# Numerator of two of four quarters moved from VectorE to GpSimd, with VectorE's work in another order

### What is the reference?

```python
# x, ctx: (64, 256, 1024) f32
def step(carry, kv_t):                        # wkv: a scan over 256 steps, per channel
    p, q, o = carry
    kt, vt = kv_t
    no = jnp.maximum(o, u + kt)
    A = jnp.exp(o - no)
    E = jnp.exp(u + kt - no)
    y = (A * p + E * vt) / (A * q + E)
    no2 = jnp.maximum(w + o, kt)
    A2 = jnp.exp(w + o - no2)
    E2 = jnp.exp(kt - no2)
    return ((A2 * p + E2 * vt, A2 * q + E2, no2), y)
...
x = x + wkv(w, u, k=layernorm(x), v=ctx)
...
h = layernorm(x)                              # per token
out = h @ W.T                                 # 1024 x 1024
logits = h @ gate_w.T                         # 8 experts, top 2, softmax
lora = jnp.einsum('etr,eor->to', hw, B)       # rank 16, weighted by the top 2
x = x + out + lora
```

### What was edited?

In quarters 0 and 2 the scan of the key-values writes the past sums to a new SBUF tile `past_sb` and VectorE makes no `num`. GpSimd multiplies `ekv` by `rho` into `num` right behind `ekv`, and adds `past_sb` at the head of `quotient`. Quarters 1 and 3 keep VectorE's `num`. VectorE's order within a quarter is also another: `low_hw` behind the past sums, keys and values turned apart with other work between, one of the two evacuations a quarter earlier, and residuals and low halves of x at other places. The three functions cut here hold the same instructions as the lines that they replace.

```diff
@@ -148,6 +148,7 @@
         num = sb("num", [P, 2, 2, T])
+        past_sb = sb("past_sb", [P, 2, T])
@@ -353,13 +354,29 @@
                 wait(pool, S["ek_ready"], n)
                 wait(pool, S["v_turned"], n)
                 wait(pool, S["y_turned"], b.ago(1).count(4, 0))
-                wait(pool, S["num_ready"], b.count(2 * PAIRS, 2 * (q - 1)))
+                if i:
+                    wait(pool, S["num_ready"], b.count(PAIRS, q - 1))
+                else:
+                    wait(pool, S["p_ready"], b.count(2 * PAIRS, 2 * (q - 1)))
                 nc.gpsimd.tensor_tensor(ekv[:, i], ek[:, i], v_t[:, i], ALU.mult).then_inc(S["ekv_ready"], 1)
                 nc.gpsimd.tensor_copy(y_t[:, b.slot(2), 2 * q:2 * q + 2, 0:1], v_t[:, i, :, 0:1]).then_inc(S["y_first"], 1)
+                if not i:
+                    wait(pool, S["ekv_ready"], n)
+                    nc.gpsimd.tensor_tensor(num[:, 0, :, 1:T], ekv[:, 0, :, 1:T],
+                                            rho[:, 2 * q:2 * q + 2].unsqueeze(2).to_broadcast([P, 2, T - 1]),
+                                            ALU.mult).then_inc(S["share_ready"], 1)
 
             def quotient(b, q):
 
-                wait(pool, S["num_ready"], b.count(2 * PAIRS, 2 * (q + 1)))
+                if q % 2:
+                    wait(pool, S["num_ready"], b.count(PAIRS, q + 1))
+                else:
+                    half = b.count(PAIRS // 2, q // 2 + 1)
+                    wait(pool, S["share_ready"], half)
+                    wait(pool, S["p_ready"], b.count(2 * PAIRS, 2 * (q + 1)))
+                    nc.gpsimd.tensor_tensor(num[:, 0, :, 1:T], num[:, 0, :, 1:T], past_sb[:, :, 1:T],
+                                            ALU.add).then_inc(S["num_added"], 1)
+                    wait(pool, S["num_added"], half)
                 wait(pool, S["r_ready"], b.count(PAIRS, q + 1))
                 nc.gpsimd.tensor_tensor(y_t[:, b.slot(2), 2 * q:2 * q + 2, 1:T], num[:, q % 2, :, 1:T], den[:, q % 2, :, 1:T],
                                         ALU.mult).then_inc(S["y_ready"], 1)
@@ -687,12 +704,15 @@
                                     src[:, b.slot(2), :, 2 * q * Q:2 * q * Q + 2 * Q].rearrange("p g (c i) -> p c g i", c=2)
                                     ).then_inc(done, 1)
 
-            def turn_in(b, q):
+            def turn_keys(b, q):
 
                 if q == 0:
                     wait(dve, e_moved[b.slot(2)], b.count_of_slot(MOVED, MOVED))
                 wait(dve, S["ek_ready"], b.count(PAIRS, q - 1))
                 turn(e_t, e_quad, b, q, S["e_turned"])
+
+            def turn_values(b, q):
+
                 if q == 0:
                     wait(dve, ctx_loaded[b.slot(2)], b.count_of_slot(16 * QUADS, 16 * QUADS))
                 wait(dve, S["ekv_ready"], b.count(PAIRS, q - 1))
@@ -757,6 +777,26 @@
+                    def expert_numbers():
...
+                    def mix_row():
...
+                    def scaled_row():
...
                     if q == 0 and s.ago(3).real:
-                        evacuate(s.ago(3), 1, 0)
                         evacuate(s.ago(3), 1, 1)
                     if q == 2 and ffn.real:
-                        evacuate(ffn, 0, 0)
                         evacuate(ffn, 0, 1)
                     if route:
                         wait(dve, S["hw_ready"], ffn.count(2, j))
@@ -788,43 +826,40 @@
                         top_there()
                     if route:
                         nc.vector.max_index(top_i[:, :], top[:, :], hl_ps[:, ER:AG]).then_inc(S["index_ready"], 1)
+                    if s.real:
+                        wait(dve, S["ekv_ready"], n)
+                        if o == 0:
+                            wait(dve, S["num_added"], s.count(PAIRS // 2, j))
+                        sums(p_ps if o else past_sb, ekv, q, S["p_ready"], expert_numbers)
+                    else:
+                        expert_numbers()
                     if o == 1 and ffn.real:
                         low_hw(ffn, j)
-                    if s.real:
-                        wait(dve, S["ekv_ready"], n)
-                        sums(p_ps, ekv, q, S["p_ready"])
-                    if route:
-                        wait(dve, S["index_ready"], ffn.count(2, j + 1))
-                        nc.vector.tensor_copy(rt[:, 0:2], top_i[:, 0:2]).then_inc(S["number_ready"], 1)
-                    if s.real:
+                    if s.real and o == 1:
                         wait(dve, S["p_ready"], s.count(2 * PAIRS, 2 * (q + 1)))
-                        with_present(num, ekv, p_ps, q, S["num_ready"], second_weight)
-                    else:
-                        second_weight()
-                    if route:
-                        wait(dve, S["second_ready"], ffn.count(2, j + 1))
-                        nc.vector.scalar_tensor_tensor(mix[:, :], expert_ps, rt[:, 0:1], w_second[:, :], ALU.is_equal,
-                                                       ALU.add).then_inc(S["mixed"], 1)
-                        wait(dve, S["mixed"], ffn.count(2, j + 1))
-                        wait(dve, S["first_ready"], ffn.count(2, j + 1))
-                        nc.vector.scalar_tensor_tensor(hw[:, :].rearrange("p (e r) -> p e r", e=NE),
-                                                       hl_ps[:, 0:ER].rearrange("p (e r) -> p e r", e=NE), rt[:, 5:6],
-                                                       mix[:, :].unsqueeze(2).to_broadcast([P, NE, R]),
-                                                       ALU.mult, ALU.mult).then_inc(S["hw_ready"], 1)
+                        with_present(num, ekv, p_ps, q, S["num_ready"])
+                    second_weight()
                     coming = (s, q + 1) if q < PAIRS - 1 else (s.ago(-1), 0)
-                    if coming[0].real and q != 1:
-                        turn_in(*coming)
+                    if q == 1 and s.ago(1).real:
+                        residual(s.ago(1), 0, 0)
+                        residual(s.ago(1), 0, 1)
+                    if q == 3 and s.ago(1).real:
+                        low_x(s.ago(1), 0, 0)
+                        low_x(s.ago(1), 0, 1)
+                    if coming[0].real:
+                        turn_keys(*coming)
+                    mix_row()
+                    if o == 1 and ffn.real:
+                        evacuate(ffn, j, 0)
+                    if coming[0].real:
+                        turn_values(*coming)
+                    scaled_row()
                     if q == 0 and ffn.real:
                         low_x(ffn, 1, 0)
                         low_x(ffn, 1, 1)
-                    if q in (1, 2) and s.ago(1).real:
-                        residual(s.ago(1), q - 1, 0)
-                        residual(s.ago(1), q - 1, 1)
-                    if coming[0].real and q == 1:
-                        turn_in(*coming)
-                    if q == 3 and s.ago(1).real:
-                        low_x(s.ago(1), 0, 0)
-                        low_x(s.ago(1), 0, 1)
+                    if q == 2 and s.ago(1).real:
+                        residual(s.ago(1), 1, 0)
+                        residual(s.ago(1), 1, 1)
 
             steps(dve, step)
 
```

More of the change, by code:

```diff
@@ L213, in wkv_ffn @@
             ln1_step exp_ready e_turned v_turned ek_ready ekv_ready q_ready p_ready
-            den_ready num_ready log_ready r_ready y_first y_ready y_turned x1_ready ln2_step xn_ready
+            den_ready share_ready num_added num_ready log_ready r_ready y_first y_ready y_turned x1_ready ln2_step xn_ready
             x_turned hi_ready lo_ready hl_ready top_ready index_ready number_ready top_scaled e2_ready log_sum first_ready second_ready mixed
@@ L758, in top_there @@
                             wait(dve, S["top_ready"], ffn.count(2, j + 1))
+                    def expert_numbers():
+                        if route:
+                            wait(dve, S["index_ready"], ffn.count(2, j + 1))
+                            nc.vector.tensor_copy(rt[:, 0:2], top_i[:, 0:2]).then_inc(S["number_ready"], 1)
+                    def mix_row():
+                        if route:
+                            wait(dve, S["second_ready"], ffn.count(2, j + 1))
+                            nc.vector.scalar_tensor_tensor(mix[:, :], expert_ps, rt[:, 0:1], w_second[:, :], ALU.is_equal,
+                                                           ALU.add).then_inc(S["mixed"], 1)
+                    def scaled_row():
+                        if route:
+                            wait(dve, S["mixed"], ffn.count(2, j + 1))
+                            wait(dve, S["first_ready"], ffn.count(2, j + 1))
+                            nc.vector.scalar_tensor_tensor(hw[:, :].rearrange("p (e r) -> p e r", e=NE),
+                                                           hl_ps[:, 0:ER].rearrange("p (e r) -> p e r", e=NE), rt[:, 5:6],
+                                                           mix[:, :].unsqueeze(2).to_broadcast([P, NE, R]),
```

(1 more changed line is left out.)

### What did one profiled run look like?

One profiled execution on the slowest core, in us unless ns is written; L12 is line 12 of the kernel. 1 busy time (PEld: TensorE's weight loads), 2 busy tenths in 40 slices (PEclk: granted clock), 3 DMA queues, 4 the chain that ended last, 5 costly groups with the idle time before them and its releaser, 6 DMA issues.

```text
span 2159.8 us, 42820 instructions
## 1 busy us (share of the span) xinstructions
PE 1957.1 (91%) x12250; PEld 1130.0 (52%) x12250; DVE 2023.5 (94%) x4664; ACT 1636.9 (76%) x3481; POOL 1008.2 (47%) x1032
## 2 busy tenths in 40 slices
PE   1399999999999999999999999999999999999999
PEld 1255555555555555555555555555555555555555
DVE  5889999999999999999999999999999999999993
ACT  3677787877877877787787788787787787778762
POOL 1444544454444544544544454445444454454440
PEclk9599999999999999999999999999999999999999
DMA  8334445445445445445445444544544544544511
GB/s 195 99 97 140 115 137 145 119 129 149 112 133 150 117 127 147 121 126 144 132 118 141 136 118 137 145 119 130 147 114 132 150 117 127 146 124 124 143 59 40
DMA packets 198217, 275.31 MB, mean 127 GB/s; under 512 B 33048, under 2 KB 164120, under 8 KB 198048
## 3 DMA queue, kind: packets, MB, share of 16 engines
q1 hardware_dynamic: 198048, 273.82, 46.5%
HBM read 139.50 MB, written 67.11 MB: 96 GB/s over the span
## 4 chain that ended last, share of the span: by engine, by line
DVE 49%; PE 22%; issue 15%; ACT 8%; SPq 3%; DMA 1%; DVEq 1%; ACTq 0%; POOL 0%; POOLq 0%
DVE p_ps L707 10%; DVE q_ps L707 7%; DVE xb L732 6%; DVE e_t L686 5%; DVE v_t L686 5%; DVE den L717 5%; PE out_ps L570 5%; PE out_ps L571 5%; PE out_ps L572 5%; ACT e_nat L419 3%; DVE x_parts L738 3%; PE yx_ps L546 3%; DVE num L717 3%; DVE xb L724 2%; PE hl_ps L554 2%
## 5 line engine op out<-in xcount | busy, mean ns | idle before, releaser
L570 PE MATMUL out_ps<-w_hi,x_parts 128*128 128x512 f16 x2048 | 777.3, 380 | 38.7 <-DVE xb L724 38.7
L571 PE MATMUL out_ps<-w_lo,x_parts 128*128 128x512 f16 x2048 | 776.6, 379 | 0.0
L572 PE MATMUL out_ps<-w_hi,x_parts 128*128 128x512 f16 x2048 | 776.4, 379 | 0.0
L352 POOL TENSOR_TENSOR ek<-e_t,grow 128x512 f32<-128x512 f32 x256 | 325.4, 1271 | 750.5 <-DVE e_t L686 750.5
L364 POOL TENSOR_TENSOR y_t<-num,den 128x510 f32<-128x510 f32 x256 | 324.7, 1268 | 292.6 <-ACT den L448 292.4
L357 POOL TENSOR_TENSOR ekv<-ek,v_t 128x512 f32<-128x512 f32 x256 | 326.5, 1275 | 22.2 <-POOL ek L352 3.3
L707 DVE TENSOR_TENSOR_SCAN q_ps<-own_ps,ek 128x255 f32<-128x255 f32 x512 | 324.4, 679 | 4.8 <-PE hl_ps L556 2.5
L572 PEld LDWEIGHTS out_ps<-w_hi,x_parts 128*128 128x128 f16 x2048 | 200.5, 98 | 242.0 <-issue 0.6
L707 DVE TENSOR_TENSOR_SCAN p_ps<-own_ps,ekv 128x255 f32<-128x255 f32 x512 | 322.8, 676 | 0.0
L570 PEld LDWEIGHTS out_ps<-w_hi,x_parts 128*128 128x128 f16 x2048 | 200.3, 98 | 211.2 <-DVE xb L724 49.5
L465 ACT ACTIVATE x_parts<-yx_ps 128x512 f16<-128x512 f32 x256 | 152.6, 596 | 203.4 <-PE yx_ps L546 203.4
(11 more groups left out here) (118 smaller groups left out, 3257.8 us busy)
## 6 DMA issues: line engine op xcount, KB each, us to landing
xb<-in_x_dram SPq DMA_DIRECT2D x128, 512.0 KB, 5.0
ctx_sb<-in_ctx_dram SPq DMA_DIRECT2D x256, 256.0 KB, 5.5
e_quad<-e_nat SPq DMA_DIRECT2D x1024, 64.0 KB, 2.0
out_dram<-xb SPq DMA_DIRECT2D x128, 512.0 KB, 2.9
xb<-in_L_ffn_W_dram SPq DMA_DIRECT2D x1, 2048.0 KB, 9.6
xn<-in_L_ffn_W_dram SPq DMA_DIRECT2D x1, 1024.0 KB, 5.9
x_parts<-in_L_ffn_W_dram SPq DMA_DIRECT2D x1, 1024.0 KB, 9.7
y_t<-in_L_ffn_A_dram SPq DMA_DIRECT2D x1, 512.0 KB
```

What stands on the lines that cost most here:

```text
L352: nc.gpsimd.tensor_tensor(ek[:, i], e_t[:, i], grow[:, 2 * q:2 * q + 2, :], ALU.mult).then_inc(S["ek_ready"], 1)
L570: nc.tensor.matmul(out_ps[o][:, :], x_hi[:, j, k, :], w_hi[:, k, at], start=(k == 0), stop=False)
L571: nc.tensor.matmul(out_ps[o][:, :], x_hi[:, j, k, :], w_lo[:, k, at], start=False, stop=False)
L572: nc.tensor.matmul(out_ps[o][:, :], x_lo[:, j, k, :], w_hi[:, k, at], start=False, stop=False)
```

### What were the times without the change?

| | before |
|---|---|
| median of 3 runs | 2160.23 us (2159.28 to 2161.72) |
| profiled execution, time | 2161.58 us |
| its span in the profile | 2159.8 us |
| TensorE (PE) busy | 1957.1 us, 91% |
| VectorE (DVE) busy | 2023.5 us, 94% |
| ScalarE (ACT) busy | 1636.9 us, 76% |
| GpSimd (POOL) busy | 1008.2 us, 47% |
| chain that ended last | DVE 49%, PE 22%, issue 15%, ACT 8% |

### Faster or slower?

Change in run time: -4.8%.

The changed kernel takes 2056.09 us (2052.27 to 2057.68, 4 runs) against 2159.76 us (2158.97 to 2161.72, 4 runs); the ratio is 0.9516, 95% interval 0.950 to 0.9533. That is 104 us less.

What follows compares the result with a forecast made beforehand. The prediction took VectorE to pace the kernel, with TensorE some 119 us of waits behind and next to bind at 2041 us. Expecting about 85 us of those, it gave 2160 - 85 = 2075 us, range 2035 to 2125 us.

Steps and rivals of the forecast that it cites:

- VectorE paces the kernel, TensorE stands some 119 us of waits behind it: Steady stretch: VectorE busy 968 of 1000 us, TensorE 943; TensorE waits 80.3 us for x's low half, 38.7 for output banks.
- The work taken off (116 us) is the main term, and the order only helps: VectorE's numerators: half of 512 instructions, 232.7 us busy, go; the new order brings x's low half and one evacuation earlier.
- VectorE's wait for the high half of hw mostly goes: VectorE waits 55.4 us for hw_hi; with its low half behind the past sums, most of that was to go.
- VectorE drops by about 170 us: VectorE: 116 us of numerators and most of the 55.4 us wait for hw_hi go, more than TensorE's 119 us.
- The limit passes to TensorE, 2041 us if its waits vanish: TensorE becomes the limit after VectorE's drop: 2160 - 119 = 2041 us if both of its waits vanish.
- "I don't expect all 119 us", because of handovers between engines: Evacuations, splits and transposes still hand over between VectorE, ScalarE and TensorE, so about 85 us of the 119 come.
- GpSimd's two operations stay off the path: GpSimd: 128 quarters x 2 x 1.27 = 325 us more, its addition fitting where it waits for the reciprocal.
- The feared delay of the next keys: GpSimd's extra operations delay keys; VectorE's first scan waits about 1.3 us in 128 quarters: about 2200 us; slower 0.08.

### Why was the prediction right in direction and size, and which steps were wrong?

The forecast was 2075 us, 2035 to 2125, faster; measured were 2056.09 us. The main cause of the gain is the new VectorE order, not the numerator work taken off VectorE: with the order alone the kernel took 2091.7 us, 70 us less than before, with the move alone 2132.9 us, 28 us less. On top of the order the move gave 36 us.

That the time came so near TensorE's own limit is in part luck: a loop through memory, which the forecast didn't have, holds the changed kernel, and with TensorE and VectorE both relieved it still took 2055.2 us, close to the 2041 us that was forecast for TensorE.

- **VectorE paces the kernel, TensorE stands some 119 us of waits behind it: right in the size of the gain, for half of the reason.** TensorE's waits for the low half of x and for an emptied output bank fell from 80.3 and 38.7 us to 6.0 and 7.3 us, 106 us in all, and the time fell by 104 us. But VectorE wasn't full: in 1000 us it stood still for 32. It was VectorE's place in a ring of handovers that cost the time, more than its work.
- **The work taken off (116 us) is the main term, and the order only helps: wrong, and this is the step that failed.** With only the low half of hw put behind the past sums, the time fell by 27 us; with the low half of x put ahead of the transposes in the last quarter as well, by 62 us. Two reorderings, with no instruction less, give over half of the whole gain. With the work taken off and the old order kept, VectorE's wait for the high half of hw grew, from 23 to 35 us in 1000: the faster engine only arrived earlier at the same wait. With the order alone VectorE was 991 of 1000 us busy and held 78% of the chain that ended last; even there the work taken off gave only 36 us, as the loop told of below came next.
- **VectorE's wait for the high half of hw mostly goes: right.** 55.4 us before, 11.2 us after, and 10.9 us with only the low half of hw moved.
- **VectorE drops by about 170 us: the terms were mis-sized.** Its busy time fell by 95 us, not 116, and the wait for the high half of hw by 44, 139 us in all. The numerators gave a little more than forecast (232.7 to 110.1 us, 123 us), but the two-element cast of the expert numbers grew from 25.9 to 63.5 us, 38 us that weren't in the sum; written to PSUM it took 19.4 us.
- **The limit passes to TensorE, 2041 us if its waits vanish: wrong.** Its waits nearly vanished and it was 990 of 1000 us busy, but with 512 of its 6144 large products left out, 110 us at their spacing of 0.216 us (its busy time fell by 78 us), the time fell by only 10 us, to 2046.4 us. With the cast in PSUM too, so that both engines had slack, it was 2055.2 us. What holds the changed kernel is a loop from batch to batch through memory: store of the output, load of x into the freed slot, norm, 16 issues of key transfers, one every 0.64 us, landing, key transpose, evacuations, store. It took 30.6 us a round there in the mean. Four transfers less (2.56 us of issues) brought 2055.2 down to 1965.7 us with no work taken off TensorE, VectorE, ScalarE or GpSimd. In the changed kernel as it stands TensorE is close behind the loop, idle for 1% of its time.
- **"I don't expect all 119 us", because of handovers between engines: right in outcome, wrong in reason.** The handovers between VectorE, ScalarE and TensorE that it named were nearly all gone from TensorE's waits. 104 us came, where about 85 were forecast.
- **GpSimd's two operations stay off the path: right.** It grew by 285 us (1008.2 to 1293.5), against 325 forecast, mostly since the product of the present share takes 1.04 us and not 1.27. The feared delay of the next keys didn't come: VectorE waited 3.2 us for keys in the whole run. What GpSimd did cost VectorE, the slower cast, cost no time: with the cast written to PSUM the kernel took 2057.7 us.

Not isolated are the last 8 of the order's 70 us (the small router operations set between large ones, the earlier evacuation and the other moves), why the kernel with both engines relieved took 9 us more than with the products left out alone (2055.2 and 2046.4 us), whether fewer bytes helped beside fewer issues, and whether the loop can be shortened in a kernel that keeps all of its work. Taking the store out of it, with the 512 products left out, gave nothing (2048.9 against 2046.4 us): from evacuation to loaded x it stayed at 11.3 us, as other issues came first and the load itself took 8 us.

### What carries over to other kernels?

An engine at 94% busy may be waiting in the wrong places rather than full: look at what its few idle microseconds wait for, and where in its order that wait stands, before counting work to remove. When the waits between engines are gone, read the chain of the new profile for a path that returns to its own start one batch later; every engine can look nearly full beside it. A test that relieves engines tells nothing of such a path until one of its own parts is shortened.

### What was unexpected of the hardware?

**A two-element cast on VectorE lasted until a GpSimd product had ended.** In the changed kernel, in order of time:

```profile
1008.37 1.26 POOL L381 TENSOR_TENSOR y_t<-num,den 128x510 f32<-128x510 f32 x1 [0.51 <-ACT den L465]
1008.65 1.00 DVE L783 CAST rt<-top_i 128x2 f32<-128x2 uint32 x1
```

The cast started inside the product and ended 0.02 us after it (1009.65 and 1009.63). So it was with 92 of the 128 casts: they took over 0.2 us, began inside such a product, and ended 0.02 to 0.03 us after it. In the run that wrote the result to PSUM, beside the same kind of product:

```profile
1027.42 1.27 POOL L382 TENSOR_TENSOR y_t<-num,den 128x510 f32<-128x510 f32 x1
...
1028.27 0.15 DVE L784 CAST own_ps<-top_i 128x2 f32<-128x2 uint32 x1
```

it took 0.15 us, and none of the 128 took over 0.17 us. The scans, which read one operand from SBUF and one from PSUM, kept their 674 to 681 ns although GpSimd's busy share rose from 47% to 63%. The Trainium skill, "SBUF — State Buffer", section "Who interferes with whom", says that a copy or cast on VectorE can, where its operands allow it, enter a mode that uses the port pair shared with GpSimd, and that whichever of the two issues first holds the pair for its whole instruction. The trace agrees with that rule: the cast, which began second, took 1.00 us to the end of the product, and with a PSUM output it wasn't held. That it is this port pair no run here shows by itself.

**Sixteen small transfers cost their issues.** In the changed kernel the last of a batch's 16 key transfers lands 2.0 us after its issue began, but it begins only 9.6 us (15 x 0.64) after the first on SyncE, about a third of a round of the loop.
